# Finishing one of the two last node tiles before the last adds, with dummy matmuls behind it, and a shorter last store

**Trace summary.** One profiled execution on the slowest core, in us unless ns is written; L12 is line 12 of the kernel. 1 busy time (PEld: TensorE's weight loads), 2 busy tenths in 40 slices (PEclk: granted clock), 3 DMA queues, 4 the chain that ended last, 5 costly groups with the idle time before them and its releaser, 6 DMA issues.

```text
span 602.6 us, 24382 instructions
## 1 busy us (share of the span) xinstructions
PE 493.9 (82%) x6746; PEld 362.4 (60%) x6746; DVE 500.6 (83%) x2281; ACT 446.2 (74%) x1627; POOL 427.4 (71%) x451
## 2 busy tenths in 40 slices
PE   6868798888888888888888888888888888888885
PEld 5768656656656665666565655665665566556564
DVE  6669769989888988898889888987898888888993
ACT  4783468887887787777777877777778777777781
POOL 4743777777777777777777777777777777777760
PEclk9789879999999999999999999999999999999997
DMA  8628444444554445444544555455445554554341
GB/s 318 236 93 273 131 118 128 129 139 125 149 153 144 129 139 155 143 131 141 153 143 122 150 155 143 122 149 155 143 116 155 153 143 121 147 156 142 117 129 32
DMA packets 56305, 87.65 MB, mean 145 GB/s; under 512 B 10662, under 2 KB 37386, under 8 KB 56274
## 3 DMA queue, kind: packets, MB, share of 16 engines
q0 software_dynamic: 19968, 54.55, 32.1%
q1 hardware_dynamic: 35888, 32.08, 16.8%
q10 hardware_dynamic: 418, 0.64, 0.3%
HBM read 71.44 MB, written 9.75 MB: 135 GB/s over the span
## 4 chain that ended last, share of the span: by engine, by line
PE 25%; POOL 24%; issue 16%; ACT 11%; DMA 10%; DVE 9%; DVEq 2%; ACTq 2%; POOLq 0%; SPq 0%
POOL arena L484 24%; PE bank L625 12%; DMA arena<-table,src_i 8%; PE bank L644 7%; ACT arena L826 5%; ACT room L820 4%; DVE arena L1107 2%; DVE room L1090 1%; PE bank L633 1%; PE bank L654 1%; DMA blocks<-in_blocks 1%; DMA table<-arena 1%; DVE sel L1038 1%; ACTq L826 1%; PE bank L557 1%
## 5 line engine op out<-in xcount | busy, mean ns | idle before, releaser
L484 POOL DMA_INDIRECT arena<-table,src_i x416 | 398.5, 958 | 132.8 <-issue 109.4
L826 ACT ACTIVATE arena<-arena,y_sb 128x64 f32<-128x64 f32 x1248 | 324.4, 338 | 32.1 <-DMA arena<-table,src_i 31.0
L625 PE MATMUL bank<-w,room 100*128 100x256 f32 x832 | 238.4, 410 | 85.9 <-ACT room L820 84.7
L625 PEld LDWEIGHTS bank<-w,room 100*128 100x128 f32 x832 | 143.0, 191 | 139.1 <-issue 58.1
L644 PE MATMUL bank<-room,sel 128*32 128x64 f32 (+1 forms) x4992 | 137.3, 242 | 0.0
L644 PEld LDWEIGHTS bank<-room,sel 128*32 128x32 f32 x4992 | 103.5, 110 | 49.6 <-issue 45.3
L844 ACT ACTIVATE arena<-bank 128x128 f32<-128x128 f32 x208 | 56.6, 272 | 91.2 <-PE bank L644 89.1
L1076 DVE TENSOR_TENSOR arena<-arena 128x128 f32<-128x128 f32 x208 | 60.8, 292 | 74.4 <-ACT arena L826 52.1
L1086 DVE TENSOR_TENSOR room<-bank,arena 128x384 f32<-128x384 f32 x208 | 114.4, 550 | 0.0
L1107 DVE TENSOR_TENSOR arena<-arena,bank 128x64 f32 x416 | 88.2, 212 | 1.6 <-PE bank L654 0.8
L1079 DVE TENSOR_TENSOR room<-bank,arena 128x256 f32<-128x256 f32 x208 | 86.8, 417 | 0.0
(11 more groups left out here) (101 smaller groups left out, 264.2 us busy)
## 6 DMA issues: line engine op xcount, KB each, us to landing
el<-el_parts SPq DMA_DIRECT2D x156, 60.0 KB
arena<-table,src_i POOLq DMA_INDIRECT x416
normed<-arena SPq DMA_DIRECT2D x23, 256.0 KB
out_nodes<-x_sb SPq DMA_DIRECT2D x25, 128.0 KB
el_parts<-arena SPq DMA_DIRECT2D x9, 240.0 KB, 2.5
x_sb<-in_x SPq DMA_DIRECT2D x2, 768.0 KB, 6.8
table<-arena SPq DMA_DIRECT2D x2, 768.0 KB, 4.3
el_sb<-in_el SPq DMA_DIRECT2D x3, 480.0 KB, 7.9
```

The costliest lines, as they stand in the source:

```text
L484: nc.gpsimd.indirect_dma_start(g_rows[:, t % SLOTS, :], None, table[:, :], bass.IndirectOffsetOnAxis(src_i[:, t:t + 1], 0)).then_inc(gathe ...
L625: last = nc.tensor.matmul(ew_ps[q % 2][:, tt, :], hid[:, g % 2, e0:e0 + P], w2[:, :], start=True, stop=True)
L826: last = nc.scalar.activation(out[:, m, :], g_rows[:, slot, (1 + m) * MUL:(2 + m) * MUL], ACT.Copy, scale=y(1 + m))
```

**Old kernel.**

| | before |
|---|---|
| median of 3 runs | 605.66 us |
| profiled execution, its own time | 604.53 us |
| span in the profile | 602.6 us |
| mean granted TensorE clock | 0.975 |
| PE busy | 493.9 us (82%) |
| DVE busy | 500.6 us (83%) |
| ACT busy | 446.2 us (74%) |
| POOL busy | 427.4 us (71%) |
| `finish` on PE (L675), share of the chain of the whole span | under 1% |

**Task.**

```python
deg = max(segment_sum(ones, dst), 1)
h = relu(layernorm(x)); h0, h1 = split(h)            # 64 scalars, 64 x 3 vector parts
f0, f1 = (h0 @ W_li0, h1 @ W_li1) * attr / 8 / sqrt(deg)
m0, m1 = (h0 @ W_lm0, h1 @ W_lm1) * attr / 8
wa, wb, wc, wd = split(silu(edge_attr_10 @ W_mlp1 / sqrt(10)) @ W_mlp2 / 10)
g0, g1 = f0[src], f1[src]; y0, y1 = split(edge_attr_4)
s_mid = segment_sum(concat(wa * g0 * y0, wb * (g1 . y1) / sqrt(3)), dst) / sqrt(deg)
v_mid = segment_sum(concat(wc * g0 * y1, wd * g1 * y0), dst) / sqrt(deg)
o0, o1 = (s_mid @ W_lo0, v_mid @ W_lo1) * attr / sqrt(128)
x = x + concat(sin(pi/8) * m0 + cos(pi/8) * o0, sin(pi/8) * m1 + cos(pi/8) * o1)
```

**Modification.** TensorE multiplies tile 23 (NT - 2) right behind its last transpose, at `q == 10` of the closing loop, waiting only for the adds up to the last six. Then come KEEP = 2 dummy matmul calls of 256 columns into bank 2, which nothing reads. Tile 24 follows as before, behind `acc_ready`. Both tiles' updates on VectorE stay behind the memset. SyncE stores 128 rows of tile 23 and 53 rows (LAST_NODES) of tile 24. The other branch keeps its order.

```diff
@@ -49,6 +49,8 @@
 BEHIND = 3
 SETTLED = BODY - 2 * ADD_LAG
 EPS = 1e-5
+LAST_NODES = NODES - (NT - 1) * P
+KEEP = 2
 C_S, C_X = math.sin(math.pi / 8), math.cos(math.pi / 8)
 
 
@@ -388,7 +390,10 @@
                 with sp.Fori(2, SUPER) as s:
                     two_rounds(s)
                 store_rows(ITERS - 1)
-                finish(ITERS - BEHIND)
+                for t in range(NT - 2, NT):
+                    sp.wait_ge(tail_done, t - NT + 3)
+                    n = P if t < NT - 1 else LAST_NODES
+                    sp.dma_start(out[t * P:t * P + n, :], x_sb[0:n, t, :]).then_inc(rows_out, 16)
             with sp.Else():
                 for k in range(NE):
                     sp.wait_ge(el_stored[k], 16 * PARTS)
@@ -665,16 +670,19 @@
                         if not (isinstance(i, int) and 8 * i + q < LAG):
                             strips(*at_pair(i, q - LAG))
 
-            def finish(t0):
+            def finish_tile(t, into):
+                for half in range(2):
+                    for n in range(2):
+                        last = nc.tensor.matmul(into[:, half * P:half * P + P], acc[:, 2 * n + half, t * P:t * P + P],
+                                                lo_w[:, 2 * n + half, :], start=(n == 0), stop=(n == 1))
+                last.then_inc(tail_mm, 1)
+
+            def finish():
                 pe.wait_ge(acc_ready, 1)
-                for t in range(t0, NT):
-                    if t >= t0 + 8:
-                        pe.wait_ge(tail_done, t - t0 - 7)
-                    for half in range(2):
-                        for n in range(2):
-                            last = nc.tensor.matmul(bank[t % 8][:, half * P:half * P + P], acc[:, 2 * n + half, t * P:t * P + P],
-                                                    lo_w[:, 2 * n + half, :], start=(n == 0), stop=(n == 1))
-                    last.then_inc(tail_mm, 1)
+                for t in range(NT):
+                    if t >= 8:
+                        pe.wait_ge(tail_done, t - 7)
+                    finish_tile(t, bank[t % 8])
 
             with pe.If(fl == 0):
                 for i in range(BEHIND + 1):
@@ -685,9 +693,15 @@
                     if q < 8:
                         edge_weights(ITERS - 1, q)
                     messages(ITERS - 1, q - ADD_LAG)
+                    if q == 8 + LAG:
+                        pe.wait_ge(add_done, ET - 2 * ADD_LAG)
+                        finish_tile(NT - 2, bank[0])
+                        for _ in range(KEEP):
+                            nc.tensor.matmul(bank[2][:, 0:2 * P], ident[:, :], w_in[:, 0:2, :], start=True, stop=True)
                     if q < 8 + LAG:
                         strips(ITERS - 1, q - LAG)
-                finish(ITERS - BEHIND)
+                pe.wait_ge(acc_ready, 1)
+                finish_tile(NT - 1, bank[1])
             with pe.Else():
                 pe.wait_ge(g_onehots, 1)
                 for t in range(ET_FULL + 1):
@@ -718,7 +732,7 @@
                             last = nc.tensor.matmul(bank[6][at:at + n, g * P:g * P + P], pr[:, block * MUL:block * MUL + n],
                                                     slow_sel[:, k, :], start=True, stop=True)
                         last.then_inc(g_msg, 1)
-                finish(0)
+                finish()
 
 
         @block.scalar
@@ -1049,11 +1063,10 @@
                 nc.vector.scalar_tensor_tensor(x_sb[:, t, :], proj_ps(NT + t), c_m[:, t:t + 1], x_sb[:, t, :],
                                                ALU.mult, ALU.add).then_inc(res_done, 1)
 
-            def finish(t0):
-                for t in range(t0, NT):
-                    dve.wait_ge(tail_mm, t - t0 + 1)
-                    nc.vector.scalar_tensor_tensor(x_sb[:, t, :], bank[t % 8][:, 0:WIDTH], c_o[:, t:t + 1], x_sb[:, t, :],
-                                                   ALU.mult, ALU.add).then_inc(tail_done, 1)
+            def finish_tile(t, ps, done):
+                dve.wait_ge(tail_mm, done)
+                nc.vector.scalar_tensor_tensor(x_sb[:, t, :], ps[:, 0:WIDTH], c_o[:, t:t + 1], x_sb[:, t, :],
+                                               ALU.mult, ALU.add).then_inc(tail_done, 1)
 
             fl = flagged(dve)
             dve.wait_ge(zeroed_p, ZERO_PIECES)
@@ -1141,7 +1154,8 @@
                         add(ITERS - 1, 8 - ADD_LAG + q, tt, base[2 * q + tt])
                 dve.wait_ge(add_done, ET)
                 nc.vector.memset(any_out[:, :], 0.0).then_inc(acc_ready, 1)
-                finish(ITERS - BEHIND)
+                finish_tile(NT - 2, bank[0], 1)
+                finish_tile(NT - 1, bank[1], 2)
             with dve.Else():
                 dve.wait_ge(zeroed_a, ZERO_PIECES)
                 for k in range(NE):
@@ -1183,7 +1197,8 @@
                         nc.vector.tensor_tensor(win, win, bank[6][:, :].rearrange("p (g n) -> p g n", g=4), ALU.add).then_inc(g_add, 1)
                         dve.wait_ge(g_add, done + 1)
                 nc.vector.memset(any_out[:, :], 0.0).then_inc(acc_ready, 1)
-                finish(0)
+                for t in range(NT):
+                    finish_tile(t, bank[t % 8], t + 1)
```

**Outcome.** The edit hardly moved the run time (-0.41%).

| | before | after |
|---|---|---|
| median | 605.88 us (6 runs, 605.30 to 606.51) | 603.52 us (6 runs, 601.81 to 605.00) |
| ratio of after to before | | 0.9959, 95% interval 0.9940 to 0.9977 |
| profiled execution, its own time | 604.53 us | 605.00 us |
| span in the profile | 602.6 us | 603.2 us |
| mean granted clock | 0.975 | 0.973 |

But the profiled execution of after is the slowest of its six, and it is 0.5 us slower than the profiled one of before. So these two traces can't show the 2.4 us; they show what the change did at the end, and where the two executions differ elsewhere.

The account below looks back on a forecast made before the run. The last ten microseconds, a chain of half-clock TensorE matmuls, a VectorE update and the last store, were taken as the bound there. 605.66 - 0.6 (TensorE) - 0.35 (store) = 604.7 us; predicted 604.8 us, range 604.1 to 605.6.

Parts of the forecast that it names:

- The step that failed: Whole kernel: 605.66 us carried over, less only the gains at the end; shifted code might cost some tenths elsewhere.
- TensorE's term: Closing matmuls: the first tile's eight fill the idle 1.5 us, the last tile runs at full clock; gain 0.6 us.
- The rise: Granted clock at the end: back to full sooner, at about 596 to 597 us, as TensorE's unbroken work begins 1.5 us sooner.
- The dummies: Before the last tile: 1.13 us at full clock, about 1.71 at half; if half stays, they eat the move's gain.
- The store's term: Last store at the kernel's end: 53 rows instead of 128 save at most 0.45 us, say 0.35 us.

Follow-up runs that it names:

- third series: 64-row last store on the whole change (ratio 0.9978) and the kernel before unchanged (1.0009), on another chip, against 19 runs of the kernel before, median 603.78 us.

**Why the prediction missed.**

The prediction took 0.6 us off for TensorE and 0.35 us for the store, and gave 604.8 us with a range of 604.1 to 605.6. Measured were 603.52 us, a ratio of 0.9959.

**The main cause.** Most of the measured 2.4 us isn't the change's. It is variation between executions and between series of runs, as it did not come back when the same kernel was measured again. In a second series the same changed kernel took 605.20 us (12 runs) against 604.92 us, a ratio of 1.0011 (0.9990 to 1.0031), which doesn't meet the first interval (0.9940 to 0.9977). Between the two series the kernel before fell by 1.0 us (605.88 to 604.92) and the changed one rose by 1.7 us (603.52 to 605.20). The kernel before, measured against itself, gave 1.0009 (0.9992 to 1.0026). Over 35 runs in one series it took from 600.79 to 608.44 us, though its six runs in the first lay within 1.2 us, and its median was 605.88, 604.92 and 603.78 us in three series.

In the traces, the change only acts behind the last adds. There the two traces of the changed kernel are 0.3 us (0.8 gained on TensorE, 0.5 lost on the store) and 0.8 us (1.4 and 0.6) shorter than before. The start of those adds, which nothing in any kernel moves on purpose, varied over eight traces from 592.58 to 595.09 us, by 2.5 us. Which of the unchanged steps made the other five executions of the first series faster isn't shown, as only the slowest of the six was traced. The second and third series ran on two different chips, and that of the first isn't on record, so a part of the chip isn't excluded either. Nor is a gain of up to about 1 us: with the last store at 64 rows the change took 602.55 us against 603.78, a ratio of 0.9978 (0.9957 to 0.9998), of which its tail shows 0.5 to 0.6 us.

**The step that failed** is that everything but TensorE's end and the last store would take the same time before and after. The sum "605.66 - 0.6 - 0.35" carries 605.66 over unchanged, and the rest was given no more than some tenths. It rested on three times of the kernel before within 0.5 us. The runs showed instead that the unchanged part moves by 2.5 us over eight traces (by 1.6 us between two of the same changed kernel), and the median of an unchanged kernel by 2.1 us between series. A range of 604.1 to 605.6 is 1.5 us wide; the changed kernel's own six runs spread over 3.2 us.

**TensorE's term** was right in its mechanism and too small: 0.6 us forecast, 0.82 us (6.13 to 5.31 from the first of the last six adds to the last update) and 1.39 us (6.13 to 4.74) measured. As forecast, the first of the two last node tiles went into the idle time, the work ran on without a gap, and the clock rose before the last tile. The three pieces of the forecast were 2.12 us for the first tile, about 1.1 for the dummies and 1.45 for the last tile. In the chain of waits of the two traces they cost 1.64, 1.71 and 0.98 us, and 1.60, 0.86 and 0.91 us. So both tiles were put too dear: the first with the time that its last result takes to come out, which overlaps with the work behind it, and the last with 0.25 us to drain on top of two times 0.61 us, which held it already (started alone at full clock, in the kernel without dummies, the eight instructions took 1.17 us).

The rise was forecast 2.6 us after the start of the unbroken run; it came 3.7 us after it in the first trace and 1.8 us after it in the second, where TensorE had worked at half clock from 594.4 to 595.5 as well, ahead of a pause of half a microsecond. In both traces the granted clock was at half from near 594.4 to near 597.8 us, and what differed was where the work lay in that stretch. In one trace of the kernel before, the half clock lasted from 592.6 to 599.4 us, in the other from 593.7 to the end at 603.2. The Trainium skill, in "TensorE: Matmul & The Clock Gate", section "What's actually happening", says that the chip watches activity in a window that runs freely and doesn't start with the kernel, so that the same kernel shows different slow stretches in different runs. The traces agree: of one kernel, 3.7 and 1.8 us from the start of the run to the rise. That the rise came in time for the last tile in both is thus partly luck.

**The dummies** were called a cost that could eat the gain. They eat 1.71 us and 0.86 us in the chain, and 0.82 and 1.39 us of gain are left. With the dummies left out and the store at 128 rows, the time from the last adds to the last update was 3.51 us instead of 5.30, at full clock by the luck of that execution; at half clock it would be some 4.5 us by estimate. Whether the dummies bring the clock up at all isn't shown, as the one trace without them never left full clock ahead of the last tile. The medians of those two kernels (603.64 and 604.50 us) lie too close for their spread to tell them apart.

**The store's term** had the wrong sign. Fewer rows were to save 0.35 us; they cost 0.5 us, as from the last update to the end it took 4.4 to 4.5 us in all three traces with 53 rows and 3.9 to 4.1 us in all four with 128. The 53 rows trickled for over 2 us at 20 to 31 GB/s, where 128 rows took about 0.8 us. With 64 rows the transfer was down to about half a microsecond, and 0.2 us came back. The Trainium skill, in "DMA: Bandwidth & Descriptors", section "Why a DMA increments its semaphore by 16 and not by 1", says that such a DMA runs on the largest number of engines up to 16 that divides the outermost size on both sides. By that rule 53, a prime, gets one engine, 64 and 128 get sixteen; the traces agree, with 1 small packet (under 512 B) at the end of the 53-row store and 16 at those of 64 and 128 rows. The forecast scaled the time with the bytes and left out that the number of rows can decide over how many engines they go.

**The chances.** A gain over 0.2% was given 0.25, no difference 0.72. The first series came out as such a gain, the second as none.

**What to carry to other kernels.**

When a change is worth a few tenths of a per cent at most, first learn how far the unchanged kernel strays by itself, from many runs and more than one trace; then judge the change by the stretch that it touches, from an event ahead of it to an event behind it, not by the median of the whole. Dummy work that is to raise the clock pays only where it doesn't stand in the way: here it held up the last tile by 0.9 to 1.7 us, and in the one trace without it the tail was 1.8 us shorter. And trim a store, if at all, to a row count that still spreads over the DMA engines: 64 rows went faster than 53 (4.2 us from the last update to the end, against 4.4 to 4.5), but no trimmed store beat 128 rows (3.9 to 4.1).

**What the runs showed of the hardware.**

- How many engines a store uses can be read from its small packets, which look like one completion per engine. The last store of the whole change (packets and MB; q1 is the store's queue, the three packets beside it are instruction loads):

```profile
DMA packets 57, 0.09 MB, mean 26 GB/s; under 512 B 1, under 2 KB 54, under 8 KB 54
...
q1 hardware_dynamic: 54, 0.05, 4.8%
```

  and with 64 rows:

```profile
DMA packets 83, 0.10 MB, mean 26 GB/s; under 512 B 16, under 2 KB 80, under 8 KB 80
...
q1 hardware_dynamic: 80, 0.07, 7.0%
```

  53 packets of a row and one small one, against 64 and 16. Of 128 rows there were 144, 16 of them small.
- The mean granted clock of the first 60 us was either 0.91 or 0.86, for the same code. The three traces with 0.91 had the first gather at 60.5 to 61.5 us, the five with 0.86 at 62.4 to 63.0. They go together; that the one makes the other wasn't tried. The main loop added a variation of its own: from the first gather to the last adds it took 530.0 to 532.4 us in the five with 0.86 and 531.9 to 533.1 us in the three with 0.91; its cause is open.
- After a stretch in which TensorE was busy about half of the time, the clock fell in seven of eight traces before the last tile, between 590.9 and 595.7 us, and in the one without dummies it hadn't fallen by 600 us: windows of 3.27 busy in 6 us and 1.94 in 4 us, both granted 1.00. In two of the three traces with the old order on TensorE it stayed at half to the end of the span (603.2 and 603.9 us).
